# Quantised attention: the four left tiles between the heads, no dummy tiles, and the first keys loaded first

## The chip, the cores and the metric

The kernel runs on one core of one Trainium2 chip. The metric is the device time of one execution in microseconds; three runs of the kernel before gave 3559.91, 3565.56 and 3572.76, so the median is 3565.56. A profile of one more execution, which took 3559.31, is what all rows below are read from.

## The reference, cut to what matters

Two decoder layers follow each other; each adds a gated cross attention and a gated mixture of experts to x of shape (8, 100, 256). The change touches only the cross attention of the second layer. It has 16 heads of 16 columns, all 800 rows of x as queries and all 8 x 1444 = 11552 rows of the context as keys, and it is quantised:

```python
q = (x @ Wq + bq).reshape(1, B * N, H, hd)          # 800 queries
kv = (cond @ Wkv + bkv).reshape(1, -1, 2, H, hd)    # 11552 keys
...
q = _fq_sym(q, axis=-1); k = _fq_sym(k, axis=-1); v = _fq_sym(v, axis=2)
attn = jnp.einsum('bhqd,bhkd->bhqk', q, k)
attn = jax.nn.softmax(attn.astype(jnp.float32), axis=-1)
attn = _fq_unsigned(attn, axis=-1)     # rounded to 0..255 steps of max/255, per row
out = jnp.einsum('bhqk,bhkd->bhqd', attn, v)
out = jnp.transpose(out, (0, 2, 1, 3)).reshape(B, N, C)
return out @ Wp + bp
```

The largest probability of a row is needed to round it, so the kernel takes the row's maximum of the scores, lets the exponential end at 255, and stores it as an integer of 8 bits.

## The kernel before, in words

The stages of the program follow each other with a barrier of all engines between them. `attention1` is the stage of the quantised attention. Before it, `kv1` and `q1` leave keys, values and queries of all heads in the chip's main memory.

**Tiles.** 800 queries are six tiles of 128 rows and a rest of 32. So each head has six *main tiles* (`QT1`), 96 in all (`NMAIN`), and the rests of four heads together make one *left tile* of 4 x 32 rows, four in all (`NLEFT`); `NTILE` is 100. The keys are cut in four ranges (`NR`) of 2888 (`RK`). A tile has eight *units* (`NU`): two for each range, of 1536 and 1352 keys.

**One tile.** PE writes the scores of a unit to three banks of PSUM (`main_scores`, lines 1718 to 1724; a left tile uses 32x32 matmuls in four column groups of the array, `left_scores`, lines 1726 to 1735). VectorE scales them, moves them to SBUF and keeps their maximum (line 1665), two units deep. When all eight are through it makes the bias of the exponential (`largest`, `bias`); ScalarE (ACT) does four exponentials, one for each range, into bytes (line 1608); SP issues a transposing DMA for each (line 1536); GpSimd (POOL) turns the bytes to bf16 (line 1594); PE multiplies with the values, in 16 columns for a main tile and 64 for a left one (`weigh`, line 1759). The values of a tile run 18 units (`VLAG`) behind its scores, piece by piece between the scores of later tiles, in PE's one queue. When a head's six tiles are through, VectorE sums the exponentials, inverts them and multiplies the outputs (`sum_up`, `invert`, `outputs`).

**Order.** It is written out by hand. Counters that only grow (semaphores) tie the engines, and every wait is for a value worked out from the tile's number. To make these formulas hold for the first tiles too, the counters start above zero (`EXP0`, `CONV0`, `EVAC0`, `DONE0`), and PE runs two *dummy tiles* of values on cleared buffers before the first scores (lines 1780 to 1782). POOL clears all of qb, one buffer of vb, pt and the pad of pi first (lines 1580 to 1583). Only half of the q loads' rows are filled, the rest of qb has to be zero.

**Loads.** All go through SP's queue. At the start SP issues the small scales, waits for POOL's clears, and issues the first head (`head`: keys, four of q, values), the queries of the left tiles, the projection's weights, its bias, and the keys and values of the first left tile in eight pieces (`left_keys`, `left_values`). PE and VectorE wait for all weights (`w_in`) before they begin. Each next head is issued behind the transposes of the second tile of a head. The left tiles come last, after all 96 main tiles. There is one buffer for their keys (kl) and one for their values (vl), so the pieces of the second to fourth are issued between the transposes of the last main tile and of the left tiles themselves, each when the piece before it in its place is used up.

The functions that the change touches follow, with the line numbers of the profile.

Of the kernel before, what the change touches and what calls it, by code (L numbers as in the profile page):

```python
# [11 lines left out]

# [12 lines left out]
P = 128  # L25
# [1045 lines left out]
NR = 4  # L1071
# [379 lines left out]
def attention1(nc, ident, q_dram, nsq_dram, nsql_dram, k_dram, v_dram, sv_dram, Wp, bp, out):  # L1451
# [7 lines left out]
    assert NTILE - NMAIN == NLEFT == 4 and QT1 == 6 and NR == 4  # L1459
    with ExitStack() as ctx:  # L1460
# [27 lines left out]
        names = ("w_in", "kv_in0", "kv_in1", "vl_in", "a_ready", "a_done", "dve_ready", "bias_done", "exp_done",  # L1488
                 "conv_done", "pv_done", "o_own", "o_evac", "set_up", "pool_own", "aot_ready", "aot_evac",
                 "res_ready", "res_done", "stored", "passed", "q_cleared", "max_found")  # L1490
        (w_in, kv_in0, kv_in1, vl_in, a_ready, a_done, dve_ready, bias_done, exp_done, conv_done, pv_done, o_own, o_evac,
         set_up, pool_own, aot_ready, aot_evac, res_ready, res_done, stored, passed, q_cleared, max_found) = (sp.sem(n) for n in names)
        N_WEIGHTS, N_HEAD = 8 + NR, 16 * (2 + NR)
        kv_in = (kv_in0, kv_in1)
        kl_in = [sp.sem(f"kl_in{g}") for g in range(NR)]
# [3 lines left out]
        EXP0, CONV0, EVAC0, DONE0 = NPAIR, 2 * NR, 2, 2  # L1499
        rng = lambda g: slice(32 * g, 32 * g + 32)  # L1500

        @block.sync
        def _(sync):
            sync.dma_start(nsq[:, 0:NMAIN], nsq_dram).then_inc(w_in, 16)
            for i in range(4):
                sync.dma_start(nsq[32 * i:32 * i + 32, NMAIN:NTILE],
                               nsql_dram.rearrange("t (l i) -> i t l", i=4)[i],
                               allow_slow_non_contiguous=True).then_inc(w_in, 16)
            sync.dma_start(svc[:, :], sv_dram.rearrange("(c p) a -> p (c a)", p=P),
                           allow_slow_non_contiguous=True).then_inc(w_in, 16)  # L1510

            def head(h, par):
                sync.dma_start(kb[:, par, :], k_dram[h]).then_inc(kv_in[par], 16)
                for g in range(NR):
                    sync.dma_start(qb[rng(g), par, g, :], q_dram[h]).then_inc(kv_in[par], 16)
                sync.dma_start(vb[:, par].rearrange("p c d -> p (c d)"),
                               v_dram[h].rearrange("p c d -> p (c d)")).then_inc(kv_in[par], 16)

            def left_keys(lt, g):
                if lt:  # L1520
                    sync.wait_ge(a_done, DONE0 + NU * (NMAIN + lt - 1) + 2 * g + 2)
# [3 lines left out]
            def left_values(lt, g):  # L1525
                if lt:
                    sync.wait_ge(pv_done, 2 * NR + NR * (NMAIN + lt - 1) + g + 1)
# [4 lines left out]
            def turn(tile, g):  # L1532

                wait_apart(sync, exp_done, EXP0 + NR * tile + g + 1, passed)
                wait_apart(sync, conv_done, CONV0 + NR * tile + g - NR + 1, passed)
                sync.dma_start_transpose(pp[:, g], pi[:, g, :].bitcast(I16)).then_inc(pt_in[g], 16)

            def pair(hp, last):
                for par in range(2):
                    for qt in range(QT1):  # L1540
                        tile = hp * (2 * QT1) + par * QT1 + qt
                        for g in range(NR):
                            turn(tile, g)
                            if last and par == 1 and qt == QT1 - 1:
                                left_keys(1, g)
                        if qt == 1 and not (last and par == 1):

                            wait_apart(sync, pv_done, NR * tile + NR, passed)
                            head(2 * hp + par + 1, 1 - par)

# [331 lines left out]
```

## Time and profile before

| | us |
|---|---|
| median of three runs (lowest, highest) | 3565.56 (3559.91, 3572.76) |
| the profiled execution | 3559.31 |
| its span, first to last instruction | 3557.6 |
| mean granted clock of TensorE, share of full speed | 0.91 |

| engine | busy us | share of the span |
|---|---|---|
| PE (matmul) | 2718.7 | 76% |
| PE (weight load) | 1740.0 | 49% |
| DVE (VectorE) | 2559.3 | 72% |
| ACT (ScalarE) | 1687.9 | 47% |
| POOL (GpSimd) | 1584.7 | 45% |

Times in the rows are counted from the start of the span. The shares are means over all stages; the stage of the change runs from about 1911 to 3317. A group of instructions by line shows how often an instruction ran, how long one took, and how long its engine sat idle just before, with what ended that (an arrow). In the timeline, SPq is SP's issuing of DMAs, which isn't counted as busy. A granted clock of 1.00 is 2.4 GHz, 0.50 is 1.2 GHz.

### The profile page before, as it was taken

Reading aid. Unit: us, or ns where it says so; the run is one execution under the profiler, and the core shown is the slowest. Engines: PE = TensorE matmul, PEld = TensorE weight load, DVE = VectorE, ACT = ScalarE, POOL = GpSimd, SP = SyncE. Lnnn points to the kernel's source line nnn. Section 1 sums busy time; section 2 is a strip of 40 time slices with the busy share of each in tenths; the row PEclk is TensorE's granted clock in tenths of the full one; section 3 lists DMA queues with packets and bytes.
Section 4 is the critical chain, followed back from the end, with each engine's and each line's share of the span. In section 5 each row is a group of like instructions: output and inputs, shape, how many; then the busy total and the mean of one; then the engine's idle time right before and its main releaser. Section 6 shows DMA issues by size and latency. Waiting matters only on the chain. (4 is left out here: it accounts for less than half of the span.)

```text
span 3557.6 us, 51152 instructions
## 1 busy us (share of the span) xinstructions
PE 2718.7 (76%) x20104; PEld 1740.0 (49%) x20104; DVE 2559.3 (72%) x3371; ACT 1687.9 (47%) x1661; POOL 1584.7 (45%) x700
## 2 busy tenths in 40 slices
PE   6899999999999948577623766666666666675597
PEld 3566666566666636466521344444444444442354
DVE  6466666666666632288892999999999999994332
ACT  2342423343424300033210788888888888884010
POOL 0122222323232310045412688888888888884000
PEclk9899999999999969799855899999999999995698
DMA  3000000000000023223224777877777877779201
GB/s 120 1 17 2 17 18 2 17 2 18 17 2 1 2 97 118 80 70 82 64 75 91 135 139 138 155 138 139 140 139 138 150 143 138 141 134 204 68 31 50
DMA packets 715358, 287.56 MB, mean 81 GB/s; under 512 B 639454, under 2 KB 696318, under 8 KB 714734
## 3 DMA queue, kind: packets, MB, share of 16 engines
q1 hardware_dynamic: 715118, 284.29, 37.8%
q8 instruction: 159, 2.61, 0.3%
q14 instruction: 81, 0.66, 0.1%
HBM read 101.38 MB, written 25.55 MB: 36 GB/s over the span
## 5 line engine op out<-in xcount | busy, mean ns | idle before, releaser
L1665 DVE CUSTOM_DVE_ANT_0 a_sc<-a_banks,a_sq 128x1536 f32<-128x1536 f32 (+1 forms) x800 | 1281.7, 1645 | 47.1 <-PE a_banks L1732 33.8
L1594 POOL TENSOR_SCALAR a_pt<-a_pp 128x3072 bf16<-128x3072 uint8 x400 | 1092.6, 2751 | 275.6 <-DMA a_pp<-a_pi 254.7
L1608 ACT ACTIVATE a_pi<-a_sc,a_nb 128x2888 uint8<-128x2888 f32 x400 | 1076.1, 2691 | 269.5 <-DVE a_nb L1638 266.5
L1721 PE MATMUL a_banks<-a_kb,a_qb 128*128 128x512 f16 (+1 forms) x2304 | 613.5, 376 | 370.1 <-DVE a_mx L1665 369.5
L309 POOL TENSOR_TENSOR a_big<-a_big 128x2400 f32<-128x2400 f32 x32 | 168.4, 5263 | 913.0 <-ACT a_big L669 913.0
L1759 PEld LDWEIGHTS a_banks<-a_vb,a_pt 128*128 128x128 bf16 x9408 | 372.7, 96 | 210.6 <-DMA a_bpb<-in_bp 34.1
L1721 PEld LDWEIGHTS a_banks<-a_kb,a_qb 128*128 128x128 f16 x2304 | 164.3, 98 | 548.3 <-DVE a_mx L1665 442.6
L1759 PE MATMUL a_banks<-a_vb,a_pt 128*128 128x16 bf16 x9408 | 386.6, 170 | 36.4 <-DMA a_bpb<-in_bp 34.0
L394 PE MATMUL a_banks<-a_QT,a_KT 128*128 128x400 f32 (+1 forms) x768 | 278.0, 514 | 0.9
L531 DVE SCALAR_TENSOR_TENSOR a_big<-a_banks,a_krs,a_mt 128x400 f32<-128x400 f32 (+1 forms) x384 | 241.2, 633 | 43.0 <-PE a_banks L394 31.4
L408 PE MATMUL a_banks<-a_big,a_V 128*128 128x400 f32 (+1 forms) x768 | 270.1, 504 | 0.0
L645 ACT ACTIVATE a_ksq<-a_banks,a_bk 128x512 f32<-128x512 f32 (+1 forms) x96 | 63.5, 662 | 378.9 <-PE a_banks L359 374.4
L566 DVE TENSOR_TENSOR a_big<-a_big,a_banks 128x1600 f32<-128x1600 f32 x96 | 169.0, 1816 | 80.4 <-PE a_banks L427 80.4
L371 PE MATMUL a_banks<-a_wv,a_cx 128*128 128x128 f32 (+1 forms) x1536 | 213.9, 300 | 0.0
L371 PEld LDWEIGHTS a_banks<-a_wv,a_cx 128*128 128x128 f32 (+1 forms) x1536 | 195.8, 202 | 22.8 <-issue 19.9
L408 PEld LDWEIGHTS a_banks<-a_big,a_V 128*128 128x128 f32 (+1 forms) x768 | 143.7, 190 | 121.7 <-issue 19.6
L394 PEld LDWEIGHTS a_banks<-a_QT,a_KT 128*128 128x128 f32 (+1 forms) x768 | 139.6, 189 | 125.3 <-DVE a_big L531 18.5
L675 ACT COPY a_total<-a_banks 128x400 f32<-128x400 f32 x32 | 15.7, 492 | 341.8 <-PE a_banks L415 341.8
L359 PE MATMUL a_banks<-a_cx,a_wk 128*128 128x512 f32 (+1 forms) x384 | 170.2, 581 | 0.5 <-ACT a_QT L627 0.5
L669 ACT ACTIVATE a_big<-a_big 128x1600 f32<-128x1600 f32 x96 | 147.9, 1541 | 12.0 <-DVE a_big L566 11.7
L1206 POOL TENSOR_TENSOR kv_vrow<-kv_vraw,kv_bias 128x512 f32<-128x512 f32 (+1 forms) x48 | 61.6, 1283 | 167.5 <-ACT kv_vraw L1276 167.5
L1240 PE MATMUL kv_kp<-kv_w,kv_ctx 128*128 128x256 f32 (+1 forms) x384 | 116.2, 431 | 23.5 <-DVE kv_kb L1305 9.3
(228 smaller groups left out, 3321.6 us busy)
## 6 DMA issues: line engine op xcount, KB each, us to landing
a_cx<-in_ctxT SPq DMA_DIRECT2D x8, 1444.0 KB, 6.0
a_kb<-k_split SPq DMA_DIRECT2D x16, 722.0 KB, 4.6
a_kl<-k_split SPq DMA_DIRECT2D x16, 722.0 KB, 9.7
kv_ctx<-in_ctxT SPq DMA_DIRECT2D x20, 512.0 KB, 4.2
k_split<-kv_kT SPq DMA_DIRECT2D x80, 128.0 KB, 2.4
m_wi<-in_wi SPq DMA_DIRECT2D x8, 1024.0 KB, 8.5
m_wo<-in_wo SPq DMA_DIRECT2D x8, 1024.0 KB, 10.8
a_pp<-a_pi SPq DMA_TRANSPOSE x400, 3.7
```

Of the source, the lines that this page charges most:

```text
L309: pool.tensor_tensor(tmp[:, :, :], pT[:, 0:6, :], pT[:, 6:12, :], ALU.add).then_inc(sum_own, 1)
L359: mm = pe.matmul(bank[3 + i][:, 0:w], wk[:, k, g * HD:(g + 1) * HD], cx[:, b % 2, k, at:at + w], start=(k == 0), stop=(k == DC - 1))
L371: mm = pe.matmul(bank[j][0:n, i * HD:(i + 1) * HD], cx[:, b % 2, k, c * P:c * P + n], wv[:, k, g * HD:(g + 1) * HD], start=(k == 0), stop= ...
L394: pe.matmul(bank[c % 3][0:n, 0:W], KT[:, c * P:c * P + n], QT[:, G * g:G * (g + 1), b * S:(b + 1) * S], start=True, stop=True).then_inc(s_ ...
L408: mm = pe.matmul(OB[:, 0:W], V[0:n, s % 2, c, :], pT[0:n, c, :], start=(c == 0), stop=(c == KC - 1))
L531: dve.scalar_tensor_tensor(out=sc[0:n, c, :].rearrange("p (h q) -> p h q", h=G), in0=bank[c % 3][0:n, 0:W].rearrange("p (h q) -> p h q", h=G),
L566: dve.tensor_tensor(pT[:, at, :], sc[:, at, :], MB[:, 0:W].unsqueeze(1).to_broadcast([P, THIRD, W]), ALU.add).then_inc(sub_done, 1)
L1594: pool.tensor_scalar(pt[:, g], pp[:, g].bitcast(U8).rearrange("p b (q s) -> p b s q", s=2), 1.0, 0.0, ALU.mult, ALU.add).then_inc(conv_don ...
L1608: act.activation(pi[:, g, 0:RK], sc[:, (NR * t + g) % NPAIR, :], ACT.Exp, bias=nb[:, t % 2:t % 2 + 1], scale=1.0, accum_out=sums[:, slot[0 ...
L1665: dve.tensor_tensor_reduce(sc[:, (NR * t + g) % NPAIR, UAT[s]:UAT[s] + w], flat[:, s * 3 * BANK:s * 3 * BANK + w], sq[:, t:t + 1].to_broad ...
L1721: mm = pe.matmul(psum[:, b, 0:w], qb[:, par, g, qt * P:(qt + 1) * P], kb[:, par, at:at + w], start=True, stop=True)
L1759: mm = pe.matmul(to, pt[0:rows, g, blk, c, :], values(g * CH + 2 * blk + c)[0:rows], start=(u == 0 and k == 0), stop=(u == NU - 1 and k == ...
```

## The change

The order of the tiles becomes a list: behind the six main tiles of heads 2, 6, 10 and 14 stands one left tile, so that the last tile is a main one. *Groups* (a head, or one left tile) take the places of heads in the waits, in the rotation of the sums' three buffers and of the two output banks; each left tile's outputs are multiplied on their own by four small VectorE operations, two tiles later. The pieces of a left tile's keys and values are issued one behind the transposes of every second tile, the first left tile's from tile 2 on, the others from four tiles after the left tile before. The counters start at zero, and waits for values of zero or less are left out; the dummy tiles, their clears of vb and pt and their waits go. VectorE clears the first half of qb, POOL the second. SP issues the keys of the first head before it waits for that clear, then q, values, the small scales (with a counter of their own, `nsq_in`) and the weights. PE waits for the weights only ahead of a left tile, VectorE only ahead of the projection.

```diff
+    LEFT_BEHIND = (2, 6, 10, 14)
+    for h in range(H1):
+        groups.append(("main", h, len(order), QT1))
+        order += [("main", h, qt) for qt in range(QT1)]
+        if h in LEFT_BEHIND:
+            groups.append(("left", LEFT_BEHIND.index(h), len(order), 1))
+            order.append(("left", LEFT_BEHIND.index(h), 0))
...
+            def head(h):
+                par = h % 2
                 sync.dma_start(kb[:, par, :], k_dram[h]).then_inc(kv_in[par], 16)
+                if h < 2:
+                    sync.wait_ge(q_cleared[par], 1)
                 for g in range(NR):
                     sync.dma_start(qb[rng(g), par, g, :], q_dram[h]).then_inc(kv_in[par], 16)
...
+            left_loads = {}
+            for lt in range(NLEFT):
+                begin = left_at[lt - 1] + 4 if lt else 2
+                for n in range(2 * NR):
+                    left_loads[begin + 2 * n] = (left_keys if n % 2 == 0 else left_values, lt, n // 2)
+            head(0)
+            sync.dma_start(nsq[:, 0:NMAIN], nsq_dram).then_inc(nsq_in, 16)
...
-            for g in range(NR):
-                left_keys(0, g)
-                left_values(0, g)
...
+            for t in range(NTILE):
                 for g in range(NR):
+                    turn(t, g)
+                kind, h, qt = order[t]
+                if kind == "main" and qt == 1 and h + 1 < H1:
+                    if t >= 2:
+                        wait_apart(sync, pv_done, NR * (t - 1), passed)
+                    head(h + 1)
+                if t in left_loads:
+                    load, lt, g = left_loads[t]
+                    load(lt, g)
...
-            pool.memset(qb[:, :, :, :], 0.0).then_inc(q_cleared, 1)
-            pool.memset(vb[:, 1], 0.0).then_inc(pool_own, 1)
-            pool.memset(pt[:, :, :, :, :], 0.0).then_inc(pool_own, 1)
-            pool.memset(pi[:, :, RK:], 0).then_inc(pool_own, 1)
-            pool.wait_ge(pool_own, 3)
+            pool.memset(qb[:, 1], 0.0).then_inc(q_cleared[1], 1)
+            pool.memset(pi[:, :, RK:], 0).then_inc(set_up, 1)
...
-            dve.wait_ge(w_in, 16 * N_WEIGHTS)
+            dve.memset(qb[:, 0], 0.0).then_inc(q_cleared[0], 1)
+            dve.wait_ge(nsq_in, 16 * 5)
...
+                    for i in range(4):
+                        rows, at = slice(32 * i, 32 * i + 32), (4 * h + i) * HD1
+                        dve.tensor_tensor(ao[0:TR, NT - 1, at:at + HD1], psum[rows, OB[j % 2], i * HD1:(i + 1) * HD1],
+                                          osc[rows, 1, 0:1].to_broadcast([TR, HD1]), ALU.mult).then_inc(o_evac, 1)
...
-            pe.wait_ge(w_in, 16 * N_WEIGHTS)
-            pe.wait_ge(set_up, 1)
-            pe.wait_ge(conv_done, CONV0)
-            for t in range(-2, 0):
-                for u in range(NU):
-                    weigh(main_values(1, QT1 + t), t, u)
             for t in range(NTILE):
+                kind, h, qt = order[t]
+                if kind == "main":
+                    if qt == 0:
+                        pe.wait_ge(kv_in[h % 2], N_HEAD * (h // 2 + 1))
+                    unit = main_scores(h % 2, qt)
+                else:
+                    pe.wait_ge(w_in, 16 * N_WEIGHTS)
+                    unit = left_scores(h)
```

## Rows read from the trace of the kernel before

**Rows 1.** Timeline of the stage's start: start us, us, engine, line, operation, idle before.

```profile
1911.13 5.43 POOL L1580 MEMSET a_qb<- 128x6400 f16 x1 [32.26 <-POOLq L52]
1911.50 2.59 SPq L1506 DMA_DIRECT2D a_nsq<-q_scale_last  x4
...
1929.27 1.82 SPq L1515 DMA_DIRECT2D a_qb<-q_int  x4
1931.14 0.42 SPq L1516 DMA_DIRECT2D a_vb<-v_int  x1
...
1940.50 6.79 PE L1759 MATMUL a_banks<-a_vb,a_pt 128*128 128x16 bf16 x192 [33.99 <-DMA a_bpb<-in_bp]
...
1947.22 2.59 PE L1721 MATMUL a_banks<-a_kb,a_qb 128*128 128x512 f16 x6
...
1948.87 1.76 DVE L1665 CUSTOM_DVE_ANT_0 a_sc<-a_banks,a_sq 128x1536 f32<-128x1536 f32 x1 [8.18 <-PE a_banks L1721]
```

**Rows 2.** Timeline of the stage's end.

```profile
3274.50 2.70 ACT L1608 ACTIVATE a_pi<-a_sc,a_nb 128x2888 uint8<-128x2888 f32 x1 [14.49 <-DVE a_nb L1638]
...
3295.21 5.84 PE L1759 MATMUL a_banks<-a_vl,a_pt 128*128 128x64 bf16 x96 [10.19 <-DMA a_vl<-v_int]
3301.09 0.96 DVE L1696 TENSOR_TENSOR a_ao<-a_banks,a_osc 32x64 f32<-32x64 f32 x4 [15.32 <-PE a_banks L1759]
```

**Rows 3.** Timeline of VectorE in the left tiles, the first and the last.

```profile
3183.15 1.75 DVE L1665 CUSTOM_DVE_ANT_0 a_sc<-a_banks,a_sq 128x1536 f32<-128x1536 f32 x1
...
3186.59 1.76 DVE L1665 CUSTOM_DVE_ANT_0 a_sc<-a_banks,a_sq 128x1536 f32<-128x1536 f32 x1
...
3190.16 1.76 DVE L1665 CUSTOM_DVE_ANT_0 a_sc<-a_banks,a_sq 128x1536 f32<-128x1536 f32 x1 [0.32 <-PE a_banks L1732]
...
3273.89 0.08 DVE L1665 DVE_READ_ACCUMULATOR2_ANT a_mx<- 128x1 f32 x1
```

**Rows 4.** Windows: us, busy of PE, PEld, DVE, ACT, POOL; PEclk, DMA, GB/s.

```profile
2300.00:2500.00 200.00, 138.95 (x1876) 85.88 (x1874) 200.00 (x288) 169.29 (x125) 169.62 (x63) 1.00 0.78 143
...
3180.00:3250.00 70.00, 51.05 (x651) 21.88 (x651) 46.62 (x69) 40.56 (x31) 38.41 (x14) 0.53 1.04 196
```

**Rows 5.** Groups by line: count, busy us, mean ns, idle before and its releaser.

```profile
L1665 DVE CUSTOM_DVE_ANT_0 a_sc<-a_banks,a_sq 128x1536 f32<-128x1536 f32 (+1 forms) x800 | 1281.7, 1645 | 47.1 <-PE a_banks L1732 33.8
```

**Rows 6.** Waits from 3180 to 3320: engine, line, waited for, us, times, longest.

```profile
DVE a_sc L1665 <- PE a_banks L1732: 33.8, 14, 11.7
```

**Rows 7.** Groups of VectorE by form: the largest clear that it does.

```profile
L589 DVE MEMSET a_big<- 128x400 f32 x1 | 0.4, 392 | 3.8 <-PE a_banks L337 3.8
```

**Rows 8.** The tile vb from 1900 to 1960: issue to landing of its load.

```profile
DMA to landing us min/median/max: 5.7/5.7/5.7
```

**Rows 9.** The tile pp from 2000 to 3100: issue to landing of its transposes.

```profile
DMA to landing us min/median/max: 3.6/3.7/6.8
```

**Rows 10.** Windows of 2 us at the start and in the first left tile.

```profile
1980.00:1982.00 2.00, 1.88 (x16) 0.93 (x15) 2.00 (x3) 2.00 (x1) 2.00 (x2) 0.50 0.07 14
...
1984.00:1986.00 2.00, 1.28 (x24) 0.81 (x21) 2.00 (x3) 2.00 (x3) 0.00 (x0) 1.00 1.03 197
...
3186.00:3188.00 2.00, 2.00 (x28) 0.69 (x24) 1.94 (x4) 1.34 (x1) 2.00 (x2) 0.50 1.02 195
```

**Rows 11.** DMA issues of the whole kernel: count, KB each, us to landing.

```profile
a_kl<-k_split SPq DMA_DIRECT2D x16, 722.0 KB, 9.7
```

**Rows 12.** Timeline of POOL before and after a head load issued at 2377.6.

```profile
2373.18 10.90 POOL L1594 TENSOR_SCALAR a_pt<-a_pp 128x3072 bf16<-128x3072 uint8 x4 [2.27 <-DMA a_pp<-a_pi]
2387.88 21.76 POOL L1594 TENSOR_SCALAR a_pt<-a_pp 128x3072 bf16<-128x3072 uint8 x8 [3.81 <-DMA a_pp<-a_pi]
```

**Rows 13.** The tile pp from 3180 to 3300: issue to landing of its transposes.

```profile
DMA to landing us min/median/max: 3.7/6.3/11.9
```

**Rows 14.** Timelines of ACT and POOL: the first tile's last exponential, and its conversions.

```profile
1974.10 2.69 ACT L1608 ACTIVATE a_pi<-a_sc,a_nb 128x2888 uint8<-128x2888 f32 x1
...
1973.09 10.90 POOL L1594 TENSOR_SCALAR a_pt<-a_pp 128x3072 bf16<-128x3072 uint8 x4 [44.27 <-DMA a_pp<-a_pi]
```

More of the change, by code:

```diff
@@ L11 @@
 from contextlib import ExitStack
+import itertools
 import numpy as np
@@ L1459, in attention1 @@
     assert NTILE - NMAIN == NLEFT == 4 and QT1 == 6 and NR == 4
+    LEFT_BEHIND = (2, 6, 10, 14)
+    groups, order = [], []
+    for h in range(H1):
[4 more added lines that the diff above has]
+            order.append(("left", LEFT_BEHIND.index(h), 0))
+    group_at = [j for j, g in enumerate(groups) for _ in range(g[3])]
+    first_of_head = {g[1]: g[2] for g in groups if g[0] == "main"}
+    left_at = [g[2] for g in groups if g[0] == "left"]
+    column = [QT1 * i + qt if kind == "main" else NMAIN + i for kind, i, qt in order]
+    evacuated = list(itertools.accumulate([1 if g[0] == "main" else 4 for g in groups]))
+    leaves = {g[2] + g[3] + 2: j for j, g in enumerate(groups)}
     with ExitStack() as ctx:
@@ L1530, in left_values, with turn @@
                                ).then_inc(vl_in, 16)
-            def turn(tile, g):
-                wait_apart(sync, exp_done, EXP0 + NR * tile + g + 1, passed)
-                wait_apart(sync, conv_done, CONV0 + NR * tile + g - NR + 1, passed)
+            def turn(t, g):
+                wait_apart(sync, exp_done, NR * t + g + 1, passed)
+                if t:
+                    wait_apart(sync, conv_done, NR * (t - 1) + g + 1, passed)
                 sync.dma_start_transpose(pp[:, g], pi[:, g, :].bitcast(I16)).then_inc(pt_in[g], 16)
[L1538 to L1541, printed above, removed]
-                        for g in range(NR):
[L1543 to L1549, printed above, removed]
-            sync.wait_ge(set_up, 1)
-            sync.wait_ge(q_cleared, 1)
-            head(0, 0)
+            left_loads = {}
[6 more added lines that the diff above has]
+            for i in range(4):
+                sync.dma_start(nsq[32 * i:32 * i + 32, NMAIN:NTILE],
+                               nsql_dram.rearrange("t (l i) -> i t l", i=4)[i],
+                               allow_slow_non_contiguous=True).then_inc(nsq_in, 16)
+            sync.dma_start(svc[:, :], sv_dram.rearrange("(c p) a -> p (c a)", p=P),
+                           allow_slow_non_contiguous=True).then_inc(w_in, 16)
             for g in range(NR):
@@ L1597, in _ @@
         @block.scalar
         def _(act):
-            act.wait_ge(set_up, 1)
-            act.nop().then_inc(exp_done, EXP0)
-            def exps(tile, t, slot, k, first=False):
-                act.wait_ge(bias_done, tile + 1)
-                act.wait_ge(o_evac, EVAC0 + slot[1])
+            for t in range(NTILE):
+                j = group_at[t]
+                act.wait_ge(bias_done, t + 1)
+                if j >= 3:
+                    act.wait_ge(o_own, 2 * j - 5)
                 for g in range(NR):
-                    if not first:
-                        wait_apart(act, pt_in[g], 16 * tile, passed)
+                    if t:
+                        wait_apart(act, pt_in[g], 16 * t, passed)
```

172 lines of the change are left out of this document (69 added, 103 removed).

## Prediction

> **What bounds the kernel now.** I read the page's busy table first, then a table of windows by stage, the groups of instructions by line, the timeline at both ends of the quantised attention, the waits of its end, and the clock in short windows. The stage starts at 1911.1 us [rows 1], and its values are finished at 3302.1 [rows 2]. Three stretches with different limits come out.
>
> The start: VectorE's first evacuation of scores begins at 1948.87, 37.74 us after the stage began [rows 1]. In that time POOL clears buffers, SP then issues the first head, PE waits for the last weight (34.0 us idle, released by the bias of the projection), runs 192 matmuls of two dummy tiles in 6.79 us, and only then the first scores.
>
> The 96 main tiles: from 1948.87 to 3183.15 [rows 1, 3], 12.86 us a tile. VectorE is busy for all of each window there, PE for 69% of it at a granted clock of 1.00, which is 2.4 GHz [rows 4]; the 800 evacuations take 1281.7 us and VectorE's idle time before them is 47.1 us in all, 33.8 of it in the left tiles [rows 5, 6]. So here only VectorE's work counts; PE, ACT, POOL and the loads have cover.
>
> The four left tiles at the end: 3183.15 to the end of the last evacuation at 3273.97, 90.82 us, 22.7 a tile [rows 3], with PE at 0.53 of its clock and the DMA engines full [rows 4]. Then a tail: VectorE's four last products end at 3302.05, 28.1 us after the last evacuation, and before them PE waited 10.2 us for values of the last left tile [rows 2].
>
> **The change part by part.**
> *The start.* The dummy tiles go (6.79 us, after the weights), and so does the wait of PE and VectorE for all weights; the clears of vb, pt and half of qb no longer stand before SP's first load. New order: SP issues the keys at once, waits until VectorE has cleared half of qb, issues four q loads and the values, then the small scales. Price of the clear: VectorE's memset of 400 elements takes 392 ns, which scaled to 3200 elements is 3.1 us; POOL cleared 6400 in 5.43, so half is 2.7 [rows 1, 7]. I take 2.7. Behind it SP issues q in 1.82 us, so the values are issued 4.6 us into the stage [rows 1]. They landed 5.7 us after issue [rows 8]: 10.3. The scales follow them: 2.59 us for four of them [rows 1], issued by about 8.0, and they are small, so they land with the values or before. From PE's first score to the first evacuation is 1.65 us [rows 1]. That is 12.0 against 37.74: **25.7 us saved**. Bounds: if POOL's clear (now 2.7 us, at the same time) and VectorE's delay each other fully, 23.0; if the values land in the 3.7 us of a transpose [rows 9], 27.7. POOL's remaining clears (q's other half and the pad of pi) are needed by the second head and the first transpose, over 40 us later. Without the dummies PE starts its scores at the low clock; it did so before too, since at 1980 the clock was still 0.50 [rows 10], so that costs nothing new.
>
> *The left tiles.* They move from the end to places behind heads 2, 6, 10 and 14, with keys and values issued one piece every second tile, the last piece seven tiles or more of work before it is multiplied in the later three (two in the first). So the waits for kl and vl go. What remains late is PE: at the first left tile of before, whose keys were there, the wide evacuations that start each pair of units stand 3.44, then 3.57 us apart [rows 3], although no transfer is waited for, because the clock, 1.00 until then, was at 0.50 (1.2 GHz) 3 us after the first of them, with PE busy for all of the window [rows 10]. A left tile is then 3.44 + 3 x 3.57 = 14.15 us, four are 56.6. After it main tiles run at the low clock until it rises. At the start the same mix (main scores with values) began 18 units after the first scores, at about 1978, and the clock was at 1.00 by 1984 [rows 10]; that is about 1.5 pairs at 3.57 instead of 12.86 / 4 = 3.21, 0.55 a tile, 2.2 for four. Each left tile now has its own six small VectorE operations; the four wide ones of before took 0.96 us, 0.24 each [rows 2], so 1.4 a tile, 5.8 for four, less about 0.7 for the last head's three, which move behind the end. Sum 56.6 + 2.2 + 5.1 = 63.9 against 90.8: **26.9 us saved**. Bounds: 39 saved, if they ran at the main tiles' pace (51.4) with no extra; none, if they stay at 22.7.
>
> The Trainium skill, "TensorE: Matmul & The Clock Gate", section "Why this matters for your kernels", says that a drop of throughput in mid-kernel is avoided by leaving no idle gaps of PE between matmul bursts. By that rule the left tiles, which have no gaps once their keys are there, would keep 2.4 GHz, and the sum would be 7 us lower (4 x 1.29 and the 2.2). The trace speaks against it: the clock fell there with PE fully busy, and the row decides.
>
> *The pieces' transfers.* All are issued by SP in between the transposes, 16 of 722 KB [rows 11] and, by their shape, 16 of 384 KB. A whole head (by its shapes 722 + 200 + 384 KB) already goes through in mid-stage: POOL's wait for the next transpose rose from 2.27 to 3.81 us [rows 12], 1.5 late, and VectorE lost next to nothing to fourteen such loads (47.1 us idle less 33.8 in the left tiles and 8.2 before the first evacuation leave 5.1 for all else) [rows 1, 5, 6]. So a piece alone costs nothing. Six of the 24 later ones (three of keys, three of values) are issued right behind a head load. At the 196 GB/s of the end [rows 4] they take 3.7 and 2.0 us, so transposes come 5.2 and 3.5 late. POOL's 2 us idle a tile is the cover; beyond it 3.2 and 1.5 reach PE, which issues in order and has the next scores queued behind the late values, and so VectorE: 14 us, less what PE's gaps absorb. I take **12 us lost**. Bounds: 0 if the cover holds, and 83 if every piece delays transposes as at the end, where their landing rose from a median of 3.7 to 6.3 [rows 9, 13], 2.6 x 32, all of it on VectorE.
>
> *The tail.* The last tile is a main one. From the last evacuation: 0.53 us to the first exponential, four of 2.69 [rows 2], 11.3; at the first tile POOL ended 7.2 us after the last of four exponentials [rows 14], 18.5; the last range's matmuls take a quarter of 5.84 [rows 2], 1.5; one product 0.25. 20.2 against 28.1: **7.9 us saved**. Bounds 6 to 9.
>
> *Sum:* 25.7 + 26.9 + 7.9 - 12 = 48.5 us. The profiled execution took 3559.3 (span 3557.6), so 3510.8; it lies 6.3 below the median of 3565.6, by which the sum would be 3517.1. I forecast 3513.
>
> **The rivals.**
> (a) *The pieces hold up the transposes each time.* For it: the end's landings [rows 13], and SP is one queue. Against it: 24 pieces came there in some 100 us, now one comes every 26, and a head's 1.3 MB cost VectorE nothing. At 2.6 us for each of 32 pieces the loss is 83 instead of 12: slower by 22, 3582. It turns the sign from 60.5 / 32 = 1.9 us a piece. Chance 4%; at half that price, 41 us, there is a gain of 19, 3540: 9%.
> The Trainium skill, "DMA: Bandwidth & Descriptors", section "Queues, rings and completion order", says that each DMA engine takes a queue's descriptors in ring order, which would make a transpose wait for all of a load issued before it. The head loads here agree in direction only: 1.3 MB, 1.5 us late.
> (b) *The clock doesn't come back after a left tile.* 78 main tiles stand behind the first one; at 4 x 3.57 = 14.28 instead of 12.86 each loses 1.4 us, 111 in all: slower by 62, 3622; it decides from 34 tiles. For it: the trace has no main tile behind a left one, and scores alone stayed at 0.50 for 30 us. Against it: scores with values brought the clock up at once [rows 10]. 3%.
> (c) *Left tiles stay as slow as before* (22.7 us each), PE's own pace and not the transfers being the cause: 3538. Against it: its first tile took 3.57 a pair with keys there. 5%.
> (d) *The left tiles keep the high clock* between full-array work, and the six collisions are covered: 19 us less, 3492. 12%. (This is where the skill's rule above would lead.)
> That the change doesn't do what it says would show as a late piece; the distances above make it unlikely, and it is in (c).
>
> **How the numbers follow.** The rivals' times go by the profiled execution. The forecast has 67%. The low end, 3490, is the forecast with the transfers free (12) and the left tiles near the main pace (11); the high end, 3540, is (a) at half price, and it also takes in (c), the start's and the tail's worse bounds together (5), and the slower base (6). Within 0.3% (10.7 us, about what a measurement can tell) lies a price of (a) between the two given: 3% of its 13. Slower: 4% of (a) and 3% of (b), 7%. Faster: 90%.
>
> **What would show it.** First evacuation 10 to 14.7 us after the stage's start; four stretches of 14 to 17 us a tile at PEclk 0.5, each followed by full clock within 7 us; VectorE idle before its evacuations of 15 to 25 us in all, part of it at tiles behind a head load with a piece; 20 us from the last evacuation to the last product. The forecast is wrong if the clock stays at 0.5 through a head, if VectorE waits at every second tile, or if the values of the first head land later than 12 us.

## The result, and the profile after

The changed kernel takes 3520.1 us (median; 3505.8 to 3522.5) against 3568.8 (3559.9 to 3572.8) in the same comparison: a ratio of 0.9859, interval 0.9825 to 0.9892, 48.7 us less. The forecast was 3513 within 3490 to 3540.

The profiled executions differ by only 41.2 us (3518.12 against 3559.31), and the reason is no part of the change: the quantised attention began at 1920.28 here and at 1911.13 before [rows 1], because the stages ahead of it were 9.15 us longer. Their length varies with the execution: the read of ln_x behind the first attention, code that no kernel of this study touches, starts between 1290.0 and 1299.3, and one and the same kernel shows 1293.8 once and 1299.1 another time. The stage itself, from its start to the first instruction of the next one, became 50.5 us shorter; what follows it is the same. So every stretch below is measured inside the stage.

The start of the changed kernel, as a timeline (start, us, engine, line, operation, output<-input, count, idle before and its releaser); it answers to [rows 1]:

```profile
1920.28 0.32 SPq L1526 DMA_DIRECT2D a_kb<-k_split  x1
1920.28 2.76 POOL L1592 MEMSET a_qb<- 128x3200 f16 x1 [32.23 <-POOLq L54]
1920.79 1.39 DVE L1618 MEMSET a_qb<- 128x1600 uint32 x1 [8.97 <-DVEq L54]
1922.21 1.72 SPq L1530 DMA_DIRECT2D a_qb<-q_int  x4
1923.98 0.42 SPq L1531 DMA_DIRECT2D a_vb<-v_int  x1
...
1927.71 2.59 PE L1713 MATMUL a_banks<-a_kb,a_qb 128*128 128x512 f16 x6 [12.05 <-DMA a_vb<-v_int]
1928.95 0.21 DVE L1620 TENSOR_SCALAR a_sq<-a_nsq 128x100 f32<-128x100 f32 x1 [6.76 <-DMA a_nsq<-q_scale_last]
1929.33 1.76 DVE L1665 CUSTOM_DVE_ANT_0 a_sc<-a_banks,a_sq 128x1536 f32<-128x1536 f32 x1 [0.17 <-PE a_banks L1713]
```

The key load stands first; the clear on VectorE holds SP until 1922.2; the values are issued 3.7 us into the stage and release PE 3.7 us later. VectorE's first evacuation starts 9.05 us after the stage's start; it was 37.74. The small scales, predicted to land with the values or before, came 1.2 us behind them (1928.95 against 1927.71); it cost nothing, since the first evacuation then still waited 0.17 us for the first scores.

The loop of 100 tiles, first the group of all 800 evacuations (answers to [rows 5]: count, busy us, mean ns, idle before), then the evacuations of the first left tile as a timeline of VectorE alone (answers to [rows 3]):

```profile
L1665 DVE CUSTOM_DVE_ANT_0 a_sc<-a_banks,a_sq 128x1536 f32<-128x1536 f32 (+1 forms) x800 | 1284.8, 1659 | 16.5 <-PE a_banks L1713 13.2 <-PE a_banks L1724 2.5
```

```profile
2158.37 1.77 DVE L1665 CUSTOM_DVE_ANT_0 a_sc<-a_banks,a_sq 128x1536 f32<-128x1536 f32 x1
2161.54 1.77 DVE L1665 CUSTOM_DVE_ANT_0 a_sc<-a_banks,a_sq 128x1536 f32<-128x1536 f32 x1
2165.00 1.76 DVE L1665 CUSTOM_DVE_ANT_0 a_sc<-a_banks,a_sq 128x1536 f32<-128x1536 f32 x1
2168.56 1.76 DVE L1665 CUSTOM_DVE_ANT_0 a_sc<-a_banks,a_sq 128x1536 f32<-128x1536 f32 x1 [0.32 <-PE a_banks L1724]
2172.14 1.76 DVE L1665 CUSTOM_DVE_ANT_0 a_sc<-a_banks,a_sq 128x1536 f32<-128x1536 f32 x1 [0.32 <-PE a_banks L1724]
2175.70 1.76 DVE L1665 CUSTOM_DVE_ANT_0 a_sc<-a_banks,a_sq 128x1536 f32<-128x1536 f32 x1 [0.31 <-PE a_banks L1713]
```

The wide evacuations that start each pair stand 3.46, 3.56, 3.58 and 3.56 us apart in the left tile (from 2161.54 on), as in its first tile before, and 3.17 ahead of it. The windows (busy of PE, PEld, DVE, ACT, POOL; PEclk, DMA share, GB/s) around the same tile, whose own matmuls run from 2160.25 to 2173.6, answer to [rows 10]:

```profile
2157.00:2159.00 2.00, 1.58 (x18) 0.90 (x19) 2.00 (x3) 2.00 (x3) 2.00 (x1) 1.00 0.74 141
2163.00:2165.00 2.00, 1.63 (x21) 0.53 (x22) 1.94 (x7) 0.15 (x2) 1.95 (x2) 0.50 0.71 130
2177.00:2179.00 2.00, 1.88 (x22) 0.94 (x19) 2.00 (x6) 0.00 (x0) 2.00 (x1) 0.50 0.87 165
2180.00:2182.00 2.00, 1.70 (x29) 1.14 (x27) 2.00 (x3) 2.00 (x3) 2.00 (x2) 1.00 0.00 0
```

The clock (PEclk) falls from 2.4 to 1.2 GHz within 3 us of the first left matmul and is back at 2.4 GHz by 2180, 6.4 us after the last. The other three left tiles show the same: a fall 2.6 to 3.7 us after the first left matmul, and a return 3 to 6.4 us after the last.

What the low clock does to PE is seen in the scores of single units, a timeline of PE from the last unit pair of the main tile on (for a left tile twelve matmuls of 32x32, four to each of three banks):

```profile
2157.04 0.82 PE L1713 MATMUL a_banks<-a_kb,a_qb 128*128 128x512 f16 x3 [0.56 <-DVE a_mx L1665]
...
2160.25 0.83 PE L1724 MATMUL a_banks<-a_kl,a_ql 32*32 32x512 f16 x12 [0.61 <-issue]
...
2161.69 0.75 PE L1724 MATMUL a_banks<-a_kl,a_ql 32*32 32x512 f16 x12 [0.22 <-DVE a_mx L1665]
...
2163.37 1.47 PE L1724 MATMUL a_banks<-a_kl,a_ql 32*32 32x512 f16 x12 [0.45 <-DVE a_mx L1665]
```

At 2.4 GHz the first two left units take 0.83 and 0.75 us, as the main tile's last two did (0.82 and 0.74); the third, at 1.2 GHz, takes 1.47.

The end of the stage, where one of the sum's terms goes astray and a stretch that it left out grows, as a timeline (answers to [rows 2]):

```profile
3235.72 0.09 DVE L1665 DVE_READ_ACCUMULATOR2_ANT a_mx<- 128x1 f32 x1
3237.23 2.69 ACT L1612 ACTIVATE a_pi<-a_sc,a_nb 128x2888 uint8<-128x2888 f32 x1
3237.73 19.04 POOL L1599 TENSOR_SCALAR a_pt<-a_pp 128x3072 bf16<-128x3072 uint8 x7 [1.59 <-DMA a_pp<-a_pi]
3256.83 0.91 PE L1750 MATMUL a_banks<-a_vb,a_pt 128*128 128x16 bf16 x24 [1.81 <-POOL a_pt L1599]
3257.77 0.26 DVE L1649 TENSOR_TENSOR a_ao<-a_banks,a_osc 128x96 f32<-128x96 f32 x1 [9.26 <-PE a_banks L1750]
3258.08 3.50 PE L1791 MATMUL a_banks<-all_ident,a_ao 128*128 128x128 f32 x14 [0.35 <-DVE a_ao L1649]
3262.19 8.01 PE L1799 MATMUL a_banks<-a_wp,a_sc 128*128 128x256 f32 x28 [0.61 <-DVE a_sc L1694]
...
3275.83 0.27 DVE L156 MEMSET ln_x<- 128x256 f32 x1 [5.19 <-PEq L54]
```

POOL converts seven ranges without a gap until 3256.77, and the last product ends at 3258.03. After it the transposes and the projection run long, and the next stage begins at 3275.83.

The stage's terms, each measured between the same events in both traces:

```
term                                         before    after   saved  predicted
stage start to first evacuation               37.74     9.05    28.7    25.7
first to last evacuation (100 tiles)        1325.10  1306.48    18.6    14.9
last evacuation to last product               28.08    22.22     5.9     7.9
last product to the next stage                15.07    17.80    -2.7     0
sum                                                             50.5    48.5
```

### The profile page after: what moved, and what is told of

Same layout as the page of the kernel before. It is cut to its first block and busy times, and to the rows that moved or that the text cites. A ratio compares the mean times of both kernels' runs of the same rounds, so it can differ in the third digit from the quotient of the medians.

```text
span 3516.3 us, 50746 instructions
## 1 busy us (share of the span) xinstructions
PE 2727.4 (78%) x19912; PEld 1733.2 (49%) x19912; DVE 2565.0 (73%) x3390; ACT 1687.9 (48%) x1661; POOL 1570.3 (45%) x698
## 5 line engine op out<-in xcount | busy, mean ns | idle before, releaser
L1665 DVE CUSTOM_DVE_ANT_0 a_sc<-a_banks,a_sq 128x1536 f32<-128x1536 f32 (+1 forms) x800 | 1284.8, 1659 | 16.5 <-PE a_banks L1713 13.2
L1713 PE MATMUL a_banks<-a_kb,a_qb 128*128 128x512 f16 (+1 forms) x2304 | 633.9, 386 | 361.6 <-DVE a_mx L1665 347.3
L1750 PEld LDWEIGHTS a_banks<-a_vb,a_pt 128*128 128x128 bf16 (+1 forms) x9216 | 367.5, 97 | 219.3 <-POOL a_pt L1599 48.3
L1750 PE MATMUL a_banks<-a_vb,a_pt 128*128 128x16 bf16 (+1 forms) x9216 | 381.6, 171 | 32.2 <-POOL a_pt L1599 32.1
```

The source lines that it names most:

```text
L1665: dve.tensor_tensor_reduce(sc[:, (NR * t + g) % NPAIR, UAT[s]:UAT[s] + w], flat[:, s * 3 * BANK:s * 3 * BANK + w], sq[:, column[t]:column[ ...
L1713: mm = pe.matmul(psum[:, b, 0:w], qb[:, par, g, qt * P:(qt + 1) * P], kb[:, par, at:at + w], start=True, stop=True)
L1750: mm = pe.matmul(to, pt[0:rows, g, blk, c, :], values(g * CH + 2 * blk + c)[0:rows], start=(u == 0 and k == 0), stop=(u == NU - 1 and k == ...
```

## The experiments

**The pieces apart from the head loads.** The theory says that six tiles lose time, because a piece goes out right behind a head load, and that a piece alone costs nothing; the rival (a) spreads a price over all 32. The edit moves a piece that would fall on a head load's tile by one tile.

```diff
-                begin = left_at[lt - 1] + 4 if lt else 2
+                at = left_at[lt - 1] + 4 if lt else 2
                 for n in range(2 * NR):
-                    left_loads[begin + 2 * n] = (left_keys if n % 2 == 0 else left_values, lt, n // 2)
+                    if order[at][0] == "main" and order[at][2] == 1:
+                        at += 1
+                    left_loads[at] = (left_keys if n % 2 == 0 else left_values, lt, n // 2)
+                    at += 2
```

> The pieces of the left tiles' keys and values are issued one every second tile as in the changed kernel, but never behind a tile with a head load. Theory (the pieces' price is six coincidences with a head load): the late tiles, which now take 12.8 + 0.7 to 3.1 us, go back to 12.8, the wait of VectorE for main scores (13.2 us) falls to about 3, and the time falls by about 11.7 us, from 3520 to 3508. Rival (each piece costs by its bytes, wherever it stands): other tiles are late in their place and the time stays at 3520.

It took 3504.1 us, ratio 0.9824 (0.9806 to 0.9843). The loop is 11.7 us shorter (1294.78), no tile behind a head load is late, and the evacuations' idle time falls from 16.5 to 5.6 us. The wait of VectorE for main scores, here line 1716, shows it (engine, line, waited for: us, times, longest), first in the changed kernel, then with the pieces apart:

```profile
DVE a_sc L1665 <- PE a_banks L1713: 13.2, 20, 2.6
```

```profile
DVE a_sc L1668 <- PE a_banks L1716: 2.2, 9, 0.3
```

**Both pieces behind a head load, each time.** The opposite: keys and values of a range go out together, behind each of twelve head loads (the first left tile's stay).

```diff
-                begin = left_at[lt - 1] + 4 if lt else 2
+                begin = left_at[lt - 1] + 2 if lt else 2
...
-                    left_loads[begin + 2 * n] = (left_keys if n % 2 == 0 else left_values, lt, n // 2)
+                    at = begin + 6 * (n // 2) if lt else begin + 2 * n
+                    left_loads.setdefault(at, []).append((left_keys if n % 2 == 0 else left_values, lt, n // 2))
...
```

> The pieces of the second to fourth left tile are issued two at a time, keys and values, each pair behind one of the twelve head loads in between (the first left tile's stay where they are). Theory (a transpose waits for the load issued ahead of it, and what exceeds POOL's two idle us reaches VectorE): 1.1 MB more behind 1.3 MB make 1.5 + 5.7 us late, so about 5 us for each of twelve, 60 instead of 11.7: 48 longer, 3568. Rival (price by bytes): 3520. Rival (a coincidence costs about 2 us whatever its size): 23 instead of 11.7, 3532.

3561.6 us, ratio 0.9994 (0.9983 to 1.0005): the change's whole gain is gone. Twelve tiles take 16.4 to 19.7 us instead of 12.78, the loop is 50.5 us longer, and the same wait grows almost fivefold:

```profile
DVE a_sc L1666 <- PE a_banks L1714: 62.1, 33, 6.4
```

So the cost lies in the order of the queue. A pair behind a head load costs 5.2 us on average (62.4 for twelve); keys behind one and values behind another cost 3.9 together in the changed kernel (11.7 for three of each).

**The changed kernel with the start of before.** It tests whether the start's gain is simply added or merely moves a wait.

```diff
+            sync.wait_ge(set_up, 1)
+            head(0)
...
+            sync.wait_ge(dummy_done, 1)
...
+            pool.memset(qb[:, :, :, :], 0.0).then_inc(pool_own, 1)
+            pool.memset(vb[:, 1], 0.0).then_inc(pool_own, 1)
+            pool.memset(pt[:, :, :, :, :], 0.0).then_inc(pool_own, 1)
...
+            dve.wait_ge(w_in, 16 * N_WEIGHTS)
...
+            for t in range(-2, 0):
...
```

> The changed kernel with the start of the kernel before: all clears on POOL ahead of the first head, PE and VectorE wait for all weights, two dummy tiles of matmuls. Theory (the start is worth its own length and nothing else): the first evacuation is again 37.7 us behind the stage's start instead of 9.1, all later stretches are as in the changed kernel, and the time is 28.7 us longer, 3549. Rival (part of the start's gain is given back later, since the first transposes and loads come closer together): 3530 to 3540, with the loop over the tiles shorter than its 1306 us.

3542.9 us, ratio 0.9934 (0.9914 to 0.9953), against 0.9859: the start is worth 0.0075 of 3568, 27 us. The first evacuation came 36.3 us after the stage's start, 27.3 later than in the changed kernel, and the loop, 1311.4 us, did not become shorter for it, as the rival had it:

```profile
1920.12 5.43 POOL L1591 MEMSET a_qb<- 128x6400 f16 x1 [32.53 <-POOLq L54]
...
1948.10 6.79 PE L1782 MATMUL a_banks<-a_vb,a_pt 128*128 128x16 bf16 x192 [32.60 <-DMA a_bpb<-in_bp]
1956.44 1.76 DVE L1669 CUSTOM_DVE_ANT_0 a_sc<-a_banks,a_sq 128x1536 f32<-128x1536 f32 x1 [8.08 <-PE a_banks L1717]
```

**The kernel before with the new start alone.** The other half of the same test: dummies and clears out and the key load first, left tiles at the end as before.

```diff
-            pool.memset(qb[:, :, :, :], 0.0).then_inc(q_cleared, 1)
-            pool.memset(vb[:, 1], 0.0).then_inc(pool_own, 1)
-            pool.memset(pt[:, :, :, :, :], 0.0).then_inc(pool_own, 1)
...
+            pool.memset(qb[:, 1], 0.0).then_inc(q_cleared[1], 1)
...
-            dve.wait_ge(w_in, 16 * N_WEIGHTS)
+            dve.memset(qb[:, 0], 0.0).then_inc(q_cleared[0], 1)
...
-            for t in range(-2, 0):
...
```

> The kernel before with the new start alone: keys first, half of q cleared by VectorE, no dummy tiles, no wait of PE and VectorE for the weights; the left tiles stay at the end. Theory (the parts add up): the first evacuation about 9 us behind the stage's start, the loop over the tiles 1325 us and the tail 28 us as before, and the time 28 us below the kernel before, 3540. Rival (with the left tiles' first pieces now landing during the first tiles' scores and transposes the loop is longer): 3548 or more.

3540.8 us, ratio 0.9918 (0.9901 to 0.9934), 0.0082 of 3567: 29 us. Its first evacuation starts 9.1 us into the stage; its loop (1325.7) and the way from its last evacuation to its last product (28.5) are those of before. No dependence between the two halves shows: the start's gain comes out as 27 or 29 us in the times, and as 27.3 or 28.6 in the traces, whichever form the left tiles have.

```profile
1922.50 2.77 POOL L1581 MEMSET a_qb<- 128x3200 f16 x1 [31.04 <-POOLq L52]
...
1931.61 1.76 DVE L1662 CUSTOM_DVE_ANT_0 a_sc<-a_banks,a_sq 128x1536 f32<-128x1536 f32 x1
```

**Left scores as one full-array matmul a bank.** Is the left tile slow because of its four 32x32 matmuls a bank? This kernel multiplies all 128 rows at once; it leaves out the separation of the four ranges, so the left tiles' scores are not those of the reference. It also waits for all four key pieces ahead of a left tile.

```diff
-                        for i in range(4):
-                            mm = pe.matmul(psum[rng(i), b, 0:w], ql[rng(g), 4 * lt + i, :], kl[rng(g), i, at:at + w],
-                                           start=True, stop=True)
+                        mm = pe.matmul(psum[:, b, 0:w], ql[:, 4 * lt:4 * lt + 4, :].rearrange("p h t -> p (h t)"),
+                                       kl[:, g, at:at + w], start=True, stop=True)
```

> The left tiles' scores are made by one matmul over the whole array for each bank, instead of four of 32x32 in four column groups; the scores of the left tiles are left out by this (other numbers stand in their place), everything else is the same. Theory (the 32x32 matmuls are what lets the clock fall): the granted clock stays at 1.00 through the four left tiles, and each takes 12.8 instead of 14.16 us, in all 5 to 6 us less. Rival (the clock falls for what stands around them, the loads or the change of operands): it falls to 0.50 there too, and a left tile takes 14 us.

3506.3 us in its one execution. The left tiles take 12.78 us like the main ones, and the clock stays at 1.00 through them. The window of 50 us that holds the first left tile, in the changed kernel and here:

```profile
2150.00:2200.00 50.00, 40.14 (x523) 21.42 (x522) 48.94 (x72) 40.51 (x31) 42.83 (x17) 0.83 0.71 127
```

```profile
2150.00:2200.00 50.00, 35.07 (x466) 21.71 (x465) 50.00 (x75) 41.94 (x31) 44.46 (x17) 1.00 0.72 135
```

PE is busy for less of it (35.07 us against 40.14, part of which is the low clock's own doing), and the clock stays at 2.4 GHz. So it is the form of the left tiles' matmuls that let the clock fall here, not the loads around them and not a want of work on PE. And VectorE is busy in all of the 50 us.

**A true full-array form, keys loaded in one piece.** To keep the reference's result, the left queries stand block-diagonally in 128 rows, and the four heads' keys of a range lie on 128 partitions, loaded by one transfer. It builds on the pieces apart and the idle matmuls of the next test.

```diff
-                sync.dma_start(kl[rng(g), :, :], k_dram[4 * lt:4 * lt + 4, rng(g), :].rearrange("h p n -> p h n")
+                sync.dma_start(kl[:, g, :], k_dram[4 * lt:4 * lt + 4, rng(g), :]
                                ).then_inc(kl_in[g], 16)
...
+                        mm = pe.matmul(psum[:, b, 0:w], ql[:, lt, :], kl[:, g, at:at + w], start=True, stop=True)
```

> As the kernel with pieces apart and idle matmuls, and the left tiles' queries stand block-diagonal in a 128x128 operand, the four heads' keys of a range under each other on 128 partitions, so that one matmul of the full array gives the same scores as four of 32x32. Theory (the 32x32 form is what makes the clock fall): the clock stays at 1.00 in the left tiles, each takes 12.8 instead of 14.2 us, 5 to 6 us in all, and with 3 us of the tail the time is 8 us below the 3504 of the pieces apart, 3496. Rival (a key piece over 128 partitions, or more clears and loads at the start, cost as much): 3504.

It missed: 3581.0 us, ratio 1.0036 (1.0023 to 1.0049), slower than before. The left tiles do take 12.79 at full clock, but the loop is 1371.9. Windows behind a key piece issued at 2090.06, and POOL's wait for the transposes behind it, as a timeline:

```profile
2096.00:2098.00 2.00, 1.33 (x24) 0.84 (x20) 2.00 (x3) 2.00 (x1) 0.32 (x1) 1.00 0.25 92
2098.00:2100.00 2.00, 1.35 (x17) 0.79 (x18) 2.00 (x5) 2.00 (x3) 0.00 (x0) 1.00 0.25 100
```

```profile
2090.85 5.47 POOL L1605 TENSOR_SCALAR a_pt<-a_pp 128x3072 bf16<-128x3072 uint8 x2 [0.88 <-DMA a_pp<-a_pi]
2104.84 10.91 POOL L1605 TENSOR_SCALAR a_pt<-a_pp 128x3072 bf16<-128x3072 uint8 x4 [8.51 <-DMA a_pp<-a_pi]
```

The DMA share is 0.25 of 16 engines: four of them carry the piece, and the transposes wait behind it. VectorE waits 80.6 us for scores in all, 36 times, about 5 us for each of the 16 key pieces.

**The same with each key piece as four transfers.** If it is the number of engines, four transfers of 32 partitions each must cure it.

```diff
-                sync.dma_start(kl[:, g, :], k_dram[4 * lt:4 * lt + 4, rng(g), :]
-                               ).then_inc(kl_in[g], 16)
+                for i in range(4):
+                    sync.dma_start(kl[rng(i), g, :], k_dram[4 * lt + i, rng(g), :]).then_inc(kl_in[g], 16)
...
```

> As the block-diagonal kernel, but each key piece (four heads' keys of a range) is issued as four transfers of 32 partitions instead of one whose outer dimension is the four heads. Theory (the single transfer ran on four of the 16 DMA engines: the DMA share was 0.25 behind it, so the next transpose came 6 us later): POOL's long waits behind a key piece go, the loop falls from 1372 to about 1290 us, and the time to 3496. Rival (it is the 128 partitions' keys themselves, or the longer row of descriptors ahead of the transposes, whatever the engines): the late tiles stay and the time remains at 3560 or more.

3498.9 us, ratio 0.9822 (0.9808 to 0.9836): faster than the kernel before, and below the changed kernel's 0.9859 and 0.9858. Against the pieces apart with idle matmuls, in the same comparison at 0.9844 (0.983 to 0.9857), the intervals overlap a little, and the pieces apart alone stood at 0.9824 in theirs: the times show no gain of the full-array form over 32x32 matmuls. Only the traces do, with a loop of 1290.9 us instead of 1294.5 to 1295.0, where 5 to 6 us were expected. VectorE hardly waits for scores any more,

```profile
DVE a_sc L1671 <- PE a_banks L1719: 2.3, 10, 0.4
```

and the clock over the window of the first left tile 1.00, from 0.83:

```profile
2150.00:2200.00 50.00, 35.22 (x466) 21.77 (x467) 50.00 (x76) 41.94 (x33) 43.87 (x17) 1.00 0.69 130
```

**Idle matmuls before the projection.** After the change PE has little to do in the last 20 us, and the projection runs long. This one adds, to the pieces apart, four 128x512 matmuls that nobody reads in each of seven gaps between the last ranges' values.

```diff
+                if k >= NU * (NTILE - 2) and k % 2 == 1 and k < NU * NTILE - 1:
+                    pe.wait_ge(a_done, NU * NTILE)
+                    for n in range(4):
+                        pe.matmul(psum[:, 0, :], qb[:, 1, 0, 0:P], kb[:, 1, 0:BANK], start=True, stop=True)
```

> As the kernel with the pieces apart, with four idle matmuls of 128x512 on PE in each of the seven gaps between the last eight ranges of values (their results are not used). Theory (the projection behind the attention became 2.7 us longer because PE, which worked 0.9 of every 2.7 us there, came to it at 1.2 GHz): the clock stays at 1.00 through the tail, the 14 transposes take 2.0 instead of 3.5 us and the 28 matmuls of the projection 6.4 instead of 8.0, and from the last output to the next stage it is 15 instead of 18 us. Rival (it is the order of the waits, not the clock): 18 us as before.

3499.8 us in its one execution. The transposes and the projection are short again, and the next stage begins 15.2 us after the last product (19.0 with the pieces apart alone):

```profile
3241.88 2.03 PE L1798 MATMUL a_banks<-all_ident,a_ao 128*128 128x128 f32 x14 [0.35 <-DVE a_ao L1652]
3244.96 6.43 PE L1806 MATMUL a_banks<-a_wp,a_sc 128*128 128x256 f32 x28 [1.06 <-DVE a_sc L1697]
```

> The kernel with pieces apart and idle matmuls in the tail once more, timed beside the block-diagonal one: 3500, with left tiles of 14.2 us; the block-diagonal kernel with four loads 5 to 6 us below it if the left tiles' pace is all that differs, the same if the 48 more transfers cost as much.

Timed, the same kernel took 3508.0 us, ratio 0.9844 (0.983 to 0.9857), no better than the pieces apart alone, and in this profile the clock fell again ahead of the transposes, which took 3.50 us, though PE had no pause above 1.09 us in the 8 us before:

```profile
3242.00:3244.00 2.00, 1.14 (x26) 0.94 (x27) 0.00 (x0) 0.00 (x0) 2.00 (x2) 1.00 0.00 0
3246.00:3248.00 2.00, 1.65 (x20) 1.49 (x17) 0.26 (x1) 0.00 (x0) 0.00 (x0) 0.50 0.00 0
```

Four profiles hold these matmuls (this kernel twice, the block-diagonal one in both forms); in two of them the transposes ran at the high clock. What decides it stays open, and the idle matmuls show no gain.

**The changed kernel once more**, with no edit, beside four of the experiments:

> The changed kernel itself once more, beside the others on one chip: 3520 us, ratio to the kernel before 0.986, if nothing but the chip's own variation stands between the calls; six late tiles behind a head load with a piece, in sum about 12 us.

3518.0 us, ratio 0.9858 (0.9842 to 0.9874). All six tiles behind a head load with a piece are late here, by about 15 us in all; in the first profile it was five, by 11.7. The two experiments that leave the pieces where they are, the old start and the full-array scores, show 16.2 and 13.2.

## Why the prediction was right

The time (3520) lies 7 us above the forecast (3513), inside its range, and the profiled stage saved 50.5 us against the 48.5 of the sum. The mechanisms of the three large terms came out as they were written, those of the end did not; each term was off by 2 to 4 us but for the coincidences. That the sum is off by only 2.0 is partly luck: 3.0 and 3.7 us more saved than predicted stand against 2.0 and 2.7 less. Two of the signs named beforehand were missed by a little: the first evacuation came at 9.05 us (10 to 14.7), the last product 22.2 us after the last evacuation (20).

*The start: 28.7 saved, 25.7 predicted.* The order of the steps was the predicted one. Two sizes were too long. The clear went out as 1600 elements of uint32 and took 1.39 us, not 2.7: the step had taken half of POOL's clear of f16 [rows 1], after scaling VectorE's clear of f32 [rows 7] to the number of f16 elements (3.1). (The Trainium skill, "VectorE: DVE Perf Modes", section "Zero memsets can be issued as uint32 (trn2)", says that a zero clear of a 2-byte type may go out as half as many 4-byte elements; the trace agrees, 1600 for 3200.) And the values landed in 3.7 us, the bound that the prediction named and did not take.

*The left tiles: 18.6 saved in the loop, 14.9 predicted.* Their own price was nearly exact: 14.16, 14.15, 14.15 and 13.90 us against 14.15. Their low clock is the cause: at 2.4 GHz the scores of a left unit take PE as long as those of a main one (0.83 and 0.82 us), at 1.2 GHz 1.47, and with full-array matmuls, which keep 2.4 GHz, the tile takes 12.78. The terms around it were somewhat too high. The first tile behind a left one lost 0.15 us at most, not 0.55 (12.93 against 12.78). The outputs cost 0.9 to 1.2 us a left tile, not 1.4, and the last head's three operations, which left the loop, had cost 0.3 there, not 0.7. Together that is 61.0 us instead of 63.9, 2.9 of the 3.7 us missed; the first three tiles, 0.8 us shorter than before, make up most of the rest.

That no idle gap brought the fall, the prediction read from a window in which PE was busy throughout [rows 10]. That window is no proof: it lies behind the fall, at 0.50, where the same work takes PE longer. The proof is what stood around the fall: pauses of 0.61, 0.22 and 0.45 us, no longer than those of the main tiles ahead (0.56 above, up to 0.62), which kept 1.00. So the Trainium skill's rule on idle gaps ("TensorE: Matmul & The Clock Gate", section "Why this matters for your kernels") does not account for the left tiles' fall.

*The six coincidences: 11.7 lost, 12 predicted.* Behind a head load with keys, tiles 29, 54 and 79 took 15.85, 15.61 and 15.92 us instead of 12.78, so 2.8 to 3.1 lost where the prediction had 3.2; behind one with values, tiles 35 and 60 took 13.50 and 14.73 and tile 85 nothing more, 0 to 1.9 for its 1.5. That it is these, and not the pieces as such, is shown from both sides: taken apart, the loop is 11.7 us shorter; put together twelve times, it is 50.5 longer. One of them, a timeline of the changed kernel:

```profile
2295.70 0.83 SPq L1526 DMA_DIRECT2D a_kb<-k_split  x1
2299.74 0.43 SPq L1537 DMA_DIRECT2D a_kl<-k_split  x1
2308.66 21.76 POOL L1599 TENSOR_SCALAR a_pt<-a_pp 128x3072 bf16<-128x3072 uint8 x8 [7.65 <-DMA a_pp<-a_pi]
2311.47 0.49 PE L1750 MATMUL a_banks<-a_vb,a_pt 128*128 128x16 bf16 x12 [3.30 <-POOL a_pt L1599]
2313.13 1.57 DVE L1665 CUSTOM_DVE_ANT_0 a_sc<-a_banks,a_sq 128x1352 f32<-128x1352 f32 x1 [2.55 <-PE a_banks L1713]
```

Head load, key piece, transposes: POOL waits 7.65 us for them instead of 2.27 to 3.81 [rows 12], PE waits 3.30 for POOL, and because it issues in order, the next scores reach VectorE 2.55 late. The chain of delays is the one that the prediction followed. One link it did not have: behind PE's pause the granted clock is at 0.50 too, from about 2310 to 2316, and VectorE waits once more, 0.33 us. That the total came within 0.3 us is partly luck, since the second profile of the same kernel shows 15.

*The tail: 5.9 saved, 7.9 predicted.* The step that failed is the distance from the last evacuation to POOL's end. Its second half was taken from the first tile, where ACT and POOL had nothing in hand [rows 14]. At the end ACT still has the exponentials of the tile before until 3237.2, so the last tile's begin 1.42 us after the last evacuation, not 0.53. And POOL runs through seven conversions of 2.72 us in a row, of which the last tile's four are the last, behind three of the tile before: it ends 8.8 us after the last exponential (3256.77 against 3247.98), not 7.2. The last range's values took 0.9 us, not 1.5. So the term is the backlog of ACT and POOL and not the last tile's own chain.

*The projection: 2.7 lost, not priced.* The sum had no term for what follows the last product. In the profile before, the transposes and the projection ran at a clock of 1.00:

```profile
3302.11 2.03 PE L1801 MATMUL a_banks<-all_ident,a_ao 128*128 128x128 f32 x14 [1.06 <-DVE a_ao L1696]
3305.12 6.43 PE L1809 MATMUL a_banks<-a_wp,a_sc 128*128 128x256 f32 x28 [0.98 <-DVE a_sc L1702]
```

In the changed kernel the clock was 0.50 until 3265, and they took 3.50 and 8.01 us. It is tempting to give this to the change: before, 96 matmuls of values ran just ahead of the transposes [rows 2], and now only the last range's are left. But the kernel before with the new start alone has the same 96 ahead of its transposes, and there the clock stayed at 0.50 through them and the transposes:

```profile
3285.92 3.50 PE L1796 MATMUL a_banks<-all_ident,a_ao 128*128 128x128 f32 x14 [1.05 <-DVE a_ao L1693]
```

Its projection took 8.21 us, and the next stage began 17.98 us after its last product, as late as here (17.80). Over all profiles of this study that stretch takes 15.1 to 19.1 us, and it is short where the clock is up: in both profiles with idle matmuls in which the transposes ran at the high clock, they took 2.03 and the projection 6.43. So the loss is the clock's, but whether the change brings it about is not shown.

The rivals: (a) fell, single pieces cost nothing once apart. (b) fell, the clock is back within one main tile. (c) fell at 14.16 us against 22.7. (d) fell on both of its conditions, though it is what the last versions reach by other means: full-array left scores and no coincidences, a loop of 1290.9 us.

## What to carry to other kernels

When a filler load shares a queue with transfers that an engine waits for, place it by what is already in the queue, not by how long before its use it must go out: here one tile's shift of a few pieces was worth 12 to 15 us in the traces, and stacking them cost all of the 49. Price a step at the end of a stage with the queues and the clock as they are there, and not from the start of the stage, where all engines are empty. And when small matmuls cost the clock, a block-diagonal operand that fills the array may be cheaper (4 us of the loop here, too little to show in the time), though its own loads must then be looked at again.

## What the runs showed of the hardware

A load whose outer dimension is 4 ran on four of the 16 DMA engines (share 0.25, 92 to 100 GB/s) and held up the transposes behind it: about 5 us for each of 16 pieces; cut into four transfers of 32 partitions it let the loop go 81 us faster (1290.9 against 1371.9). (The Trainium skill, "DMA: Bandwidth & Descriptors", section "Why a DMA increments its semaphore by 16 and not by 1", says that the engines used are the largest number up to 16 that divides the slowest dimension on both sides; 0.25 agrees with 4 of 16.)

32x32 matmuls, four to a bank, let the granted clock fall from 1.00 to 0.50, 2.6 to 3.7 us after the first of them, in the first left tile with no pause of PE above 0.62 us in the 20 us ahead; one full-array matmul in the place of the four held it at 1.00 with PE busy for 35.07 of 50 us. At 1.00 a wide unit (1536 keys) of either form took PE 0.82 to 0.83 us, at 0.50 1.46 to 1.47.
